# All eight expert bias rows kept on chip, with VectorE picking each tile's row by a register offset

**Profile.** How to read it: one execution, slowest core, us unless ns; L and a number is a source line. 1 busy time by engine, 2 the same in 40 slices (tenths; PEclk the granted TensorE clock), 3 DMA queues, 4 the chain that set the end, 5 groups by cost and what they waited for, 6 DMA issues and landing times. The chain is left out here.

```text
span 1324.3 us, 15965 instructions
## 1 busy us (share of the span) xinstructions
PE 1275.9 (96%) x5952; PEld 1028.9 (78%) x5952; DVE 900.7 (68%) x1371; ACT 703.4 (53%) x884; POOL 190.0 (14%) x182
## 2 busy tenths in 40 slices
PE   7999999999999999999999999999999999998994
PEld 5889877777898777778987777789877777787773
DVE  6217787684577876845877877467778776876644
ACT  4334556657644566576345665753556658631431
POOL 4230001001110010012000100120001000112352
PEclk9999999999999999999999999999999999999997
DMA  6730001122430020224300200320101005775597
GB/s 224 240 118 21 12 1 59 44 90 59 162 100 13 1 83 20 90 71 151 98 13 1 94 1 25 84 80 24 61 1 36 1 24 159 246 232 189 173 302 261
DMA packets 72668, 121.25 MB, mean 92 GB/s; under 512 B 10479, under 2 KB 33007, under 8 KB 72592
## 3 DMA queue, kind: packets, MB, share of 16 engines
q1 hardware_dynamic: 60432, 83.65, 19.9%
q0 software_dynamic: 9008, 30.56, 6.9%
q10 hardware_dynamic: 3152, 6.03, 1.3%
HBM read 92.62 MB, written 48.49 MB: 107 GB/s over the span
## 5 line engine op out<-in xcount | busy, mean ns | idle before, releaser
L790 DVE TENSOR_TENSOR work<-banks,work 128x1024 fp32r<-128x1024 f32 (+3 forms) x248 | 294.7, 1188 | 169.2 <-ACT banks L724 160.5
L723 ACT ACTIVATE work<-banks 128x1024 fp32r<-128x1024 f32 (+3 forms) x248 | 247.4, 998 | 272.0 <-PE banks L911 272.0
L770 DVE TENSOR_REDUCE a_m_part<-banks 128x1 f32<-128x512 f32 (+1 forms) x512 | 311.8, 635 | 46.9 <-PE banks L885 42.8
L919 PE MATMUL banks<-work,values_hi 128*97 128x512 f32 (+1 forms) x960 | 301.9, 396 | 0.0
L724 ACT ACTIVATE banks<-banks 128x1024 f32<-128x1024 f32 (+3 forms) x248 | 245.9, 992 | 0.0
L885 PE MATMUL banks<-a_kt_hi,a_q_hi 96*128 96x512 f32 (+1 forms) x512 | 193.4, 384 | 5.5 <-DVE a_m_part L770 5.5
L919 PEld LDWEIGHTS banks<-work,values_hi 128*97 128x97 f32 (+1 forms) x960 | 154.3, 163 | 53.9 <-ACT group_result L733 2.3
L909 PE MATMUL banks<-a_q_hi,a_kt_hi 97*128 97x512 f32 (+1 forms) x480 | 190.8, 397 | 2.6 <-DVE work L790 2.6
L910 PE MATMUL banks<-a_q_lo,a_kt_hi 96*128 96x512 f32 (+1 forms) x480 | 190.3, 396 | 0.0
L911 PE MATMUL banks<-a_q_hi,a_kt_lo 96*128 96x512 f32 (+1 forms) x480 | 189.2, 394 | 0.0
L919 PE MATMUL banks<-work,values_lo 128*97 128x512 f32 (+1 forms) x480 | 189.0, 394 | 0.0
(11 more groups left out here) (190 smaller groups left out, 1472.9 us busy)
## 6 DMA issues: line engine op xcount, KB each, us to landing
slot_rows<-empty_slots SPq DMA_DIRECT2D x8, 2112.0 KB, 12.2
landing<-context_t POOLq DMA_DIRECT2D x14, 768.0 KB, 8.1
queries_t<-queries_leaving SPq DMA_DIRECT2D x24, 256.0 KB, 2.5
queries_landing<-queries_t POOLq DMA_DIRECT2D x16, 384.0 KB, 3.8
sums_spread<-softmax_sums SPq DMA_DIRECT2D x16, 384.0 KB, 3.1
attended_t<-group_result SPq DMA_DIRECT2D x16, 384.0 KB, 3.4
values_lo<-attended_t SPq DMA_DIRECT2D x8, 768.0 KB, 5.4
e_xg<-slot_rows SPq DMA_DIRECT2D x21, 264.0 KB, 4.1
```

What stands on the lines that cost most here:

```text
L723: nc.scalar.activation(p_at(0, g)[0:m, cols], s_in[:, cols], ACT.Exp, scale=SCALE)
L770: nc.vector.reduce_max(m_part[:, j, c:c + 1], m_ps[:, n % 2, 0:JOB_CHUNKS[c][1]], AX_X).then_inc(mm_reduced, 1)
L790: nc.vector.tensor_tensor(p_at(1, g)[0:m, cols], full[:, cols], p_at(0, g)[0:m, cols], ALU.subtract).then_inc(p_split if whole else p_half ...
L919: last = nc.tensor.matmul(o_ps[0:R, half, :], stationary, moving, start=(t == 0 and n == 0), stop=(t == NTL - 1 and n == 2))
```

**Old kernel.**

| what | value |
|---|---|
| median of 3 runs | 1323.37 us |
| profiled execution, its own time | 1326.09 us |
| profiled execution, span | 1324.3 us |
| TensorE busy | 1275.9 us (96%) |
| VectorE busy | 900.7 us (68%) |
| ScalarE busy | 703.4 us (53%) |
| expert tiles, from the first product to the last | about 1225.8 to 1305.5 us of the span |
| `e_z` on VectorE waiting for `e_b_start` transfers | 8.1 us in 4 waits |
| loads of one bias row to 128 partitions | 256 KB each, 23 of them (one per tile), 22 inside the last 102 us |

**Computes.**

```python
def _L0_ffn_ref(x, W_gate, b_gate, W_e, b_e):
    TOP_K = 2                                   # B, S, D, H, E = 4, 256, 512, 512, 8
    logits = x @ W_gate + b_gate
    _, top_idx = jax.lax.top_k(logits, TOP_K)
    y_all = jax.nn.relu(jnp.einsum('bsd,edh->bseh', x, W_e) + b_e)
    y = jnp.take_along_axis(y_all, top_idx[..., None], axis=2)
    return y.mean(axis=2)
x = x + _L0_xattn_ref(_layernorm(x, axis=-1), ctx_4096, Wq, Wk, Wv, Wo)
x = x + _L0_ffn_ref(_layernorm(x, axis=-1), W_gate, b_gate, W_e, b_e)
```

**Modification.** Before, each tile's bias row was loaded from DRAM to all partitions, into one of three buffers. Now two transfers load all eight rows (`b_all`): six rows at the place where three tile loads stood, two more when the split of expert 4 has freed their place. VectorE reads the planned expert from `bias_plan` into a register for each tile and adds that row. To make room, the ring of split tile inputs has four places in place of five, `z` moves over `x2_raw`, and `r` goes beside the tile inputs. With four places, `round_x(4)` and `split_x(4)` move behind the split of the later weights.

```diff
-        RING, XG, XT, RR, YB = 3, 3, 5, 3, 6
+        RING, XG, XT, RR, YB = 3, 3, 4, 3, 6
...
-        r = at("work", "e_r", [P, RR, H])
-        z = at("work", "e_z", [P, 2, H])
-        b_work = at("work", "e_b_work", [P, H])
+        b_all = at("work", "e_b_all", [P, E, H])
+        B_EARLY = WO_PART // (4 * H)
...
+        z = nc.alloc_sbuf_tensor_at("e_z", [P, 2, H], F32, offset=places["landing"])
...
-        b_start = at("start", "e_b_start", [P, 2, H])
+        r = at("start", "e_r", [P, RR, H])
...
-        def load_b(engine, j):
-            expert = engine.value_load(bias_plan[0:1, j:j + 1], min_val=0, max_val=E - 1)
-            engine.dma_start(b_bc[j % 3], be[bass.ds(expert, 1), :].squeeze(0).partition_broadcast(P)).then_inc(b_loaded[j % 3], 16)
...
-            for j in range(3):
-                load_b(sp, j)
+            sp.dma_start(b_all[:, 0:B_EARLY, :], be[0:B_EARLY, :].partition_broadcast(P)).then_inc(b_loaded[0], 16)
...
                 if j == EARLY_TILES + XG - 1:
-                    for n in range(3, j - BIAS_LAG + 1):
-                        sp.wait_ge(z_done, n - 2)
-                        load_b(sp, n)
-                if j >= EARLY_TILES + XG:
-                    sp.wait_ge(z_done, j - BIAS_LAG - 2)
-                    load_b(sp, j - BIAS_LAG)
+                    sp.wait_ge(later_split, CREDIT + 2)
+                    sp.dma_start(b_all[:, B_EARLY:E, :], be[B_EARLY:E, :].partition_broadcast(P)).then_inc(b_loaded[1], 16)
...
             round_x(3)
-            round_x(4)
             for e in range(FIRST, E):
                 for h in range(2):
                     round_later(e, h)
+            round_x(4)
             round_x(5)
...
                 relu(j)
-                if TILES - 2 * BIAS_LAG <= j < TILES - BIAS_LAG:
-                    load_b(act, j + BIAS_LAG)
...
             def add_bias(j):
+                if j == 0:
+                    for loaded in b_loaded:
+                        dve.wait_ge(loaded, 16)
+                    dve.wait_ge(early_planned, 1)
+                    dve.wait_ge(planned, 1)
+                expert = dve.value_load(bias_plan[0:1, j:j + 1], min_val=0, max_val=E - 1)
                 dve.wait_ge(y_done, j + 1)
-                dve.wait_ge(b_loaded[j % 3], 16 * (j // 3 + 1))
                 if j >= 2:
                     dve.wait_ge(r_done, j - 1)
-                nc.vector.tensor_tensor(z[:, j % 2, :], ey_at[j % YB], b_bc[j % 3], ALU.add).then_inc(z_done, 1)
+                nc.vector.tensor_tensor(z[:, j % 2, :], ey_at[j % YB], b_all[:, bass.ds(expert, 1), :].squeeze(1), ALU.add
+                                        ).then_inc(z_done, 1)
...
             find_slots(NT - 1)
-            split_x(4)
             make_plan()
             for e in range(FIRST, E):
                 for h in range(2):
                     split_later(e, h)
+            split_x(4)
             split_x(5)
```

More of the change, by code:

```diff
@@ L1122, in output_and_routed_experts @@
         assert taken["work"] <= places["work"] + HALF_WORK
-        r = at("work", "e_r", [P, RR, H])
-        z = at("work", "e_z", [P, 2, H])
-        b_work = at("work", "e_b_work", [P, H])
-        assert taken["work"] <= places["work"] + HALF_WORK + WO_PART
+        b_all = at("work", "e_b_all", [P, E, H])
+        B_EARLY = WO_PART // (4 * H)
+        assert taken["work"] <= places["work"] + 2 * HALF_WORK
         later_raw = [gap_raw[0][:], gap_raw[1][:], tail_raw[:, 0, :, :], tail_raw[:, 1, :, :],
                      keys_raw[:, 0, :, :], keys_raw[:, 1, :, :], work_raw[:, 0, :, :], work_raw[:, 1, :, :]]
+        z = nc.alloc_sbuf_tensor_at("e_z", [P, 2, H], F32, offset=places["landing"])
         x2_raw = at("landing", "x2_raw", [P, 2, NC, P])
@@ L1148, in output_and_routed_experts @@
         xt_lo = at("start", "e_xt_lo", [P, XT, NC, P], F32R)
-        b_start = at("start", "e_b_start", [P, 2, H])
+        r = at("start", "e_r", [P, RR, H])
         assert taken["start"] <= places["landing"]
-        b_bc = [b_start[:, 0, :], b_start[:, 1, :], b_work[:]]
         chosen_rows = nc.alloc_sbuf_tensor_at("e_chosen_rows", [P, TOP_K, NT, H], F32, offset=places["weights"])
@@ L1217, in output_and_routed_experts @@
         xg_loaded = [sem(f"e_xg_loaded{s}") for s in range(XG + 1)]
-        b_loaded = [sem(f"e_b_loaded{s}") for s in range(3)]
+        b_loaded = [sem(f"e_b_loaded{s}") for s in range(2)]
         xt_turned = sem("e_xt_turned")
@@ L1231, in output_and_routed_experts @@
         AHEAD = 2
-        BIAS_LAG, X1_FROM = 3, 12
+        X1_FROM = 12
         LAG, CAUGHT_UP = 2, 8
```

**Predicted.** Only the last 100 us change: TensorE runs 23 tiles at 3.23 us each, and tile 20's scatter sets the end. Gains of 1.1 + 0.8 + 0.5, or 2.4 us, give 1321.0 us, range 1317.5 to 1324.5.

**After the run.** The kernel needs nearly the same time, 0.33% more.

The changed kernel takes 1327.68 us (median of 8 runs, 1325.39 to 1330.7); the kernel before, in the same comparison, 1324.26 us (8 runs). The ratio is 1.0033, with a 95% interval of 1.0018 to 1.0049: slower by a third of a per cent, 3.4 us by the medians.

What follows compares the result with a forecast made beforehand.

Steps and rivals of the forecast that it cites:

- The step that failed: At tile 4's start: with its split behind the later weights, TensorE starts tile 4 about 3.4 us later.
- the sum: Total over the last 100 us: 1.1 + 0.8 + 0.5, or 2.4 us less.
- 1.9 us of gain: Kernel end: 1.1 us from tile 20 ending its wait earlier plus 0.8 us from less competition by bias loads.
- The slower clock: After the pause before tile 4: TensorE slows, a pair of products taking 1.05 us and not 0.63 or 0.72.
- the strongest way to the other side: Pause before tile 4 slows TensorE, register reads delay catching up; tile 20 ends 3 us late, kernel takes 1325 us.
- The slack: Six tiles from tile 4 took 23.8 us against 19.4; these 4.4 us swallow the delay of tile 4.
- the 0.5 us that I added as gain: Six tiles from tile 4: about 0.5 us of gain left after slack of 4.4 us swallows the delay.
- The gain at the end: Kernel end: tile 20's scatter issued 1.1 us earlier, plus 0.8 us as bias loads stop competing with transfers.
- less contention: Kernel end: single bias loads no longer compete with the scatter and the row loads, estimated at 0.8 us.
- The register reads: VectorE, last stage: reads of the planned expert fall into its idle time; no cost in the total.

**Why the prediction was wrong.**

The prediction was 1321.0 us, 2.4 us faster, and it gave the chance 0.09 to slower by over 0.3%. The kernel got slower: 1327.68 us against 1324.26 by the medians, a ratio of 1.0033.

**The main cause of the slowdown** is a pause of TensorE of 9.26 us ahead of the products of tile 2. To fit eight bias rows, the change cut the ring of split tile inputs to four places and put the rounding and split of tile 4 behind the split of the later weights. The turned rows of tile 4 lie in bank 4, which is also the bank that the product of tile 2 is written to, and `expert_tile` has that wait in its code (`TURNED_IN_G + 1 if j == 2`). So tile 2 stood until VectorE was through with the weights. Moving that split alone, in the kernel before, gave a pause of 9.79 us and 1332.2 us against 1322.47. Putting it back, with all eight biases and the register reads kept, took the pause away and gave 1316.88 us against the same 1322.47. Giving tile 2 another bank moved the pause to tile 4 and cut it to 4.0 us, with 1321.49 us.

**The step that failed** is the one that said the moved split holds tile 4 alone, by 3.4 us. I asked when tile 4 needs its own split, and not who else waits for the place that the split frees. The forecast of 3.4 us was fair for tile 4 itself: once tile 2 had another bank, tile 4 began 3.3 us later than in the kernel before, counted from the first product of tile 0 (16.75 against 13.41 us), behind a pause of 4.0 us. That this kernel's 1321.49 us lies near the forecast is luck: slower products took 2.5 us that the sum had put at nothing, and from the last sum to the end its trace shows 13.8 us against 18.8 before, where the sum had counted on 1.9 us of gain.

**The slower clock** stood in the prediction as half of the strongest way to the other side (the pause slows TensorE, register reads delay the catching up, 1325 us), and at nothing in its sum. That half came true. The changed kernel ran at a granted clock of 0.50, 1.2 GHz, for 3.9 us after the pause: nine passes from 1240.30 to 1244.27, 3.97 us, where nine at 0.70 us for three take 2.1, or 1.9 us more. A pause of 4.0 us was enough to bring it about in the kernel with another bank, where 12 passes took 5.28 us, 2.5 us more than at the full clock; behind the pause of 9.79 us, with the split moved alone, 15 passes took 6.39 us, 2.9 us more. The Trainium skill, "TensorE: Matmul & The Clock Gate", Part 1 on the HAM clock gate, says that the clock has two levels, follows how busy the engine has been, and is throttled unless activity releases it. The traces agree: 0.50 in the windows behind all three pauses, and 1.00 in the changed kernel between 1244.20 and 1252.00.

**The slack** had about the size that I gave it, but the delay was three times what I let it take up. I read 4.4 us of idle time between tiles 4 and 10 and let it swallow 3.4 us whole. Counted from the first product of tile 0, the kernel before began tile 4 at 13.4 us and tile 10 at 37.2. The changed kernel began them at 24.6 and 45.6: 11.2 us late (the pause of 9.26 and 1.9 of slow products) and then 8.4, so 2.8 us were taken up. With another bank for tile 2, tile 4 began 3.3 us late, slow products added 2.5, and tile 10 began 2.1 us late: 3.7 us were taken up. But the 0.5 us that I added as gain is not shown, and my reason for the idle time, row loads among bias loads and late sums, was not the main one: with the biases on chip and the split early, tiles 4 to 9 still took 22.9 us, against 23.8 before. Of the idle time left in that kernel, one piece of 0.86 us ended with a row load; another of 0.94 us ended at 1241.04, 0.2 us after the split of tile 5, which stands behind the late weights. TensorE's timeline of the changed kernel, first products of tiles 4 and 10:

```profile
1248.13 0.71 PE L30 MATMUL banks<-e_w,e_xt_hi 128*128 x2
...
1269.12 0.72 PE L30 MATMUL banks<-e_w,e_xt_hi 128*128 x2
```

**The gain at the end** was forecast with the right sign, by a path that held in its first links only. I put 1.1 us on the wait of tile 19's sum for its bias row, which pushed the scatter of tile 20 back, and 0.8 us on less contention, an estimate for which I had no row. The wait did go: before, tile 19's sum began 2.9 us after the end of its product (1298.12 against 1295.24), and now 0.3 us (1301.46 against 1301.15). The scatter of tile 20 began 3.5 us after the end of its product (1301.92 against 1298.47), and now 2.5 (1306.92 against 1304.39), so 0.9 us sooner where I had forecast 1.1. What I did not foresee is that this scatter then no longer sets the end: the chain goes from TensorE's last products through the last sum and VectorE's additions. From the last sum to the end, the kernel before took 18.8 us and the changed one 14.0, 4.8 us less. That size rests on one execution of each, and that of the kernel before took 1326.09 us, above its median. Moreover the kernel before with only the split moved took 15.1 us there, with every bias load still in place; its sum of tile 19 began 0.5 us after its product (1306.85 against 1306.33). So how much of the 4.8 us comes from loads that are gone, and how often the row of tile 19 came late before, stays open. By the medians, all eight biases on chip with the split early took 1316.88 us against 1322.47, 5.6 us less. The sum of tile 19 in the kernel before, and the scatter of tile 20 in the changed one, from their timelines:

```profile
1298.12 0.69 DVE L1728 TENSOR_TENSOR e_z<-banks,e_b_start 128x512 f32<-128x512 f32 x1 [4.17 <-DMA e_b_start<-b_e]
```

```profile
1306.92 0.98 POOL L1294 DMA_INDIRECT chosen_rows<-e_r,e_ids  x1 [2.27 <-ACT e_r L1447]
```

**The register reads** cost nothing that the runs show, as forecast: the kernel that kept them and split early was the fastest. In steady state VectorE still waits 1.59 us for TensorE ahead of each sum, with the read done in that time. Timeline of VectorE in the changed kernel, and then the operations of the read by its line (duration min/median/max, first and last start):

```profile
1301.46 0.69 DVE L1721 TENSOR_TENSOR e_z<-banks,e_b_all 128x512 f32<-128x512 f32 x1 [1.59 <-PE banks L30]
1302.42 0.69 DVE L1528 TENSOR_TENSOR e_xt_lo<-banks,e_xt_hi 128x512 fp32r<-128x512 f32 x1 [0.27 <-ACT e_xt_hi L1441]
```

```profile
L1717 DVEq TENSOR_LOAD <-e_bias_plan x23: 302/314/894, 1249.2 to 1308.0; - x23
L1717 DVEq FUSED_REGOPS  x23: 190/190/206, 1249.8 to 1308.3; - x23
```

One read is about 0.31 + 0.19 = 0.5 us of VectorE's sequencer, in a tile of 3.24 us.

**What to carry to other kernels.**

When an operation that empties a buffer is moved later, list everyone who waits for that buffer: its own consumer, and whoever writes to the place next. Here a bank shared by tile 4's turned rows and tile 2's product turned a delay of 4 us into one of 9. Room on chip that is bought with a later split can cost more than it brings: the same eight biases lose 0.33% with the split moved and gain 0.38% with the result rows put into another buffer that is free by then. And a pause of TensorE is charged with the slow products behind it (1.9 to 2.9 us here), not only with its length.

**What the runs showed of the hardware.**

A pause of 4.0 us was enough for the products behind it to run at a granted clock of 0.50; passes came at 1.28 us for three in place of 0.70, for 5.3 us; behind pauses of 9.26 and 9.79 us, for 4.0 and 6.4 us. A row address from a register made no sum slower: 0.69 us for 128x512, as with a fixed address.
